# One decoder layer with a top-2 mixture of experts: in the second pipeline step, gate and up products before the row transposes

## What was changed

The row transposes of stage X become a local function. In step 1 (the second step) it is called behind the gate and up products of slot 0; in all other steps it is called where the transposes stood. The waits go along with the instructions that they guard, and no instruction is added or removed.

```diff
--- before.py
+++ after.py
@@ -609,10 +609,13 @@
                         n = min(P, FH - f * P)
                         mm = pe.transpose(vp[0:n, f * P:(f + 1) * P], hsb[:, f * P:f * P + n], idm)
                     mm.then_inc(s["m_hT"], 1)
-                if X:
+                def turn_rows():
                     pe.wait_ge(s["m_xg"], 16 * (k + 1))
                     wait_prev(pe, s["m_xlo"], k)
                     turn(t0[:], xn).then_inc(s["m_xT"], 1)
+                first = isinstance(k, int) and k == 1
+                if X and not first:
+                    turn_rows()
                 if M1:
                     pe.wait_ge(wlo_ok[0], 2 * need)
                     pe.wait_ge(wlo_ok[1], 2 * need)
@@ -625,6 +628,8 @@
                             w_lo = wexp[:, bass.ds(par1, 1), 1, a:a + FH].rearrange("p o n -> p (o n)")
                             mm = three(qk_ps[:, g, 0:FH], f, xnT_hi, xnT_lo, w_hi, w_lo, f == 0, f == KD - 1)
                     mm.then_inc(s["m_gu"], 1)
+                if first:
+                    turn_rows()
                 if M2:
                     pe.wait_ge(s["m_hlo"], k - 1)
                     wait_prev(pe, s["m_yok"], k - 2)
```

## The computation

```
scores = einsum('btd,ed->bte', x, Wg)
topk_s, topk_i = top_k(scores, 2)
probs = softmax(topk_s)
w = scatter of probs to the chosen experts
for e in range(8):
    h = silu(x @ W1[e].T) * (x @ W2[e].T)      # gate, up
    y = y + w[..., e:e+1] * (h @ W3[e].T)      # down
return x_in + y
```

## Baseline

| | |
|---|---|
| median of 3 runs | 688.82 us |
| profiled execution | 688.42 us, span 686.4 us |
| TensorE matmul busy | 599.2 us (87%) |
| VectorE / ScalarE / GpSimd busy | 66% / 53% / 38% |
| chain that ended last | TensorE 80%, issue 8%, VectorE 6%, DMA 2% |
| mean granted TensorE clock | 0.935 |
| indirect gathers of rows (GpSimd) | 38, 1002 ns mean on the engine |

### Profiler output for the unedited kernel

One profiled execution on the slowest core, in us unless ns is written; L12 is line 12 of the kernel. 1 busy time (PEld: TensorE's weight loads), 2 busy tenths in 40 slices (PEclk: granted clock), 3 DMA queues, 4 the chain that ended last, 5 costly groups with the idle time before them and its releaser, 6 DMA issues.

```text
span 686.4 us, 15373 instructions
## 1 busy us (share of the span) xinstructions
PE 599.2 (87%) x4588; PEld 517.6 (75%) x4589; DVE 452.8 (66%) x895; ACT 365.3 (53%) x843; POOL 260.1 (38%) x255
## 2 busy tenths in 40 slices
PE   3999999999999999999743246999999999999982
PEld 2777778887888887788532146999999999999971
DVE  4766989889898998888876981544444553535330
ACT  5658777888877788777854003333333341414210
POOL 1222313332313332213222132646565675656431
PEclk9999999999999999999975556999999999999995
DMA  9600111111111111112310401738374765654432
GB/s 324 252 2 2 47 47 63 45 51 47 51 60 62 35 60 48 47 64 106 148 62 36 155 17 31 204 71 215 76 206 83 200 151 138 150 141 76 80 58 31
DMA packets 24477, 64.21 MB, mean 94 GB/s; under 512 B 3056, under 2 KB 3056, under 8 KB 22384
## 3 DMA queue, kind: packets, MB, share of 16 engines
q1 hardware_dynamic: 16064, 43.96, 18.4%
q0 software_dynamic: 8368, 19.67, 15.1%
HBM read 45.00 MB, written 18.61 MB: 93 GB/s over the span
## 4 chain that ended last, share of the span: by engine, by line
PE 80%; issue 8%; DVE 6%; DMA 2%; POOL 1%; ACT 1%; POOLq 0%; SPq 0%; DVEq 0%; ACTq 0%
PE qk_ps L397 12%; PE qk_ps L398 11%; PE qk_ps L399 11%; PE t L403 7%; PE vp L397 4%; PE att L483 4%; PE vp L398 4%; PE vp L399 4%; PE att L398 3%; PE att L399 3%; PE att L397 3%; PE att L488 3%; PE att L475 3%; PE qk_ps L403 2%; PE att L494 2%
## 5 line engine op out<-in xcount | busy, mean ns | idle before, releaser
L397 PE MATMUL qk_ps<-wbig,xnT_hi 128*128 (+1 forms) x424 | 154.5, 364 | 8.6 <-issue 4.9
L398 PE MATMUL qk_ps<-wbig,xnT_hi 128*128 (+1 forms) x424 | 147.7, 348 | 0.0
L399 PE MATMUL qk_ps<-wbig,xnT_lo 128*128 (+1 forms) x424 | 147.6, 348 | 0.0
L397 PEld LDWEIGHTS qk_ps<-wbig,xnT_hi 128*128 128x128 f32 x424 | 81.3, 192 | 15.4 <-issue 11.5
L248 POOL TENSOR_TENSOR yT<-num,rden 128x512 f32<-128x512 f32 x16 | 20.6, 1289 | 174.2 <-issue 143.4
L399 PEld LDWEIGHTS qk_ps<-wbig,xnT_lo 128*128 128x128 f32 x424 | 81.0, 191 | 5.8
L398 PEld LDWEIGHTS qk_ps<-wbig,xnT_hi 128*128 128x128 f32 x424 | 81.4, 192 | 4.1
L657 ACT ACTIVATE scratch<-att,nb 128x128 f32<-128x128 f32 x256 | 73.4, 394 | 1.7 <-DVE nb L878 1.5
L835 ACT ACTIVATE kT<-qk_ps 128x352 f32<-128x352 f32 x37 | 17.2, 464 | 102.9 <-PE qk_ps L399 102.9
L1207 DVE TENSOR_TENSOR qT<-qk_ps,kT 128x352 f32<-128x352 f32 x37 | 19.4, 525 | 77.9 <-ACT kT L835 77.9
L307 POOL DMA_INDIRECT y_out<-o_sb,ids_out x37 | 59.0, 1594 | 6.1 <-issue 5.9
(11 more groups left out here) (189 smaller groups left out, 1424.2 us busy)
## 6 DMA issues: line engine op xcount, KB each, us to landing
wraw<-w_moe SPq DMA_DIRECT2D x16, 1088.0 KB, 5.3
vT<-ctxT SPq DMA_DIRECT2D x16, 256.0 KB, 2.7
ctx_rows<-ctx SPq DMA_DIRECT2D x16, 256.0 KB, 3.0
y_out<-xres SPq DMA_DIRECT2D x16, 256.0 KB, 2.1
x3n_rows<-x3n SPq DMA_DIRECT2D x16, 256.0 KB, 2.0
xres<-x SPq DMA_DIRECT2D x7, 512.0 KB, 10.5
scratch<-w_qkv SPq DMA_DIRECT2D x4, 512.0 KB, 6.8
scratch<-w_qkv SPq DMA_DIRECT2D x1, 1024.0 KB, 10.2
```

The source lines that it names most:

```text
L397: pe.matmul(dst, hi[:, k, :], w_hi, start=first, stop=False)
L398: pe.matmul(dst, hi[:, k, :], w_lo, start=False, stop=False)
L399: return pe.matmul(dst, lo[:, k, :], w_hi, start=False, stop=last)
```

## Expected

Where the change acts, two serial gathers were taken to bound the kernel, with TensorE idle beside them. Of 3.8 us gained, some 3.3 go into a new wait, leaving about 0.5: 688.5 us, from 686.8 to 691.0.

## Measured

Change in run time: +0.26%.

The changed kernel took 690.58 us (median of 18 runs, 689.03 to 691.74) against 688.76 us before (18 runs): ratio 1.0026, 95% interval 1.0019 to 1.0033. That is 1.8 us slower, a small loss, but clear of the noise. The profiled execution took 690.32 us, with a span of 688.3 us.

What follows compares the result with a forecast made beforehand.

Steps and rivals of the forecast that it cites:

- The start of slot 0's products: Slot 0's first gate product, at 418.19 before, would start at about 414.4, 3.8 us earlier.
- The gather as a new wait: Between slot 0's and slot 1's products: the gather of slot 2 comes after them, taking back some 3.3 us of 3.8.
- the time behind them: From slot 1's products on, TensorE sets the pace for 250 us and hands the shift on.
- The clock: TensorE nearly idle from 421.5 to 425.6: the clock could fall, making the gain of about 0.5 us uncertain.
- The prediction's strongest way to a loss: Clock at half for all 24 products of slot 1: 2.9 us more, less 0.5 gained, so about 691.2 us.
- That half: Slot 1's products: a clock fall for half of them costs 1.5 us.

Runs made afterwards that it cites:

- the second comparison: The changed kernel run again without an edit, against the kernel before on the chip of the other runs: 689.81 us against 687.51, ratio 1.0032.

## Looking back

### Why the prediction came out on the wrong side

The prediction gave 688.5 us as the likeliest time, a shade faster than before, and named a fall of the clock as the way to a loss. Its terms add up to 688.3 (688.8 less 0.5); the 0.2 more has no term behind it. The measured 690.58 us lies inside its range of 686.8 to 691.0, but on the other side: the kernel is 1.8 us slower. A slot below is one of the groups of 128 rows on which the expert pipeline works; slot 0 is the first.

**The main cause.** With slot 0's products first, the transposes of slot 1 come about 4 us later, counted from the transposes of slot 0 (9.2 us instead of 5.3). They free the only row buffer, so the gather of slot 2 (3.35 us) starts after them and no longer runs under the products. TensorE stands nearly idle until it lands, the granted clock falls to half as TensorE goes on, and about half of slot 1's 24 products take 0.29 us instead of 0.16: 5.51 us for the block in place of 3.93, 1.6 us lost. Three runs show it. With fifteen products that nothing reads put into the gap, and the gather no earlier, the clock stayed up, the block took 3.93 us and the kernel took 687.88 us against 689.81 for the change alone and 687.51 for the kernel before, on the same chip. With a second buffer for slot 1's rows, so that the gather ran under the products again, it took 685.77 us. With the old order and only the gather of slot 2 delayed it took 691.09 us, with the same gap, the same fall and a block of 5.18 us.

**The start of slot 0's products: right, oversized.** The prediction counted 3.8 us. The traces show 3.0 (first product 3.1 us after slot 0's transposes instead of 6.05). Some 0.5 of the difference is that TensorE's first weight load and product did not follow their last operand, `xnT_lo`, at once: the chain has 0.60 us of issue between the two, where 0.1 was counted. The rest is a reading: 418.19 was taken as the start of the first product before, and that is where the chain's piece begins, behind the transposes; in the timeline the product starts at 417.84.

**The gather as a new wait: right.** Of the 3.8 us the prediction let 3.3 us go back into the wait for slot 2's rows and slot 1's products start 0.5 us earlier than before. They started 0.4 us earlier in the first trace of the change and 0.5 in the second (14.64 and 14.47 us after slot 0's transposes, against 15.01). With the second row buffer, and so without that wait, they started at 12.40 us, 2.6 earlier. What the sum says of the time behind them holds too: from the end of slot 1's products to the issue of the last scatter both traces take 244.0 us (430.73 to 674.77 and 432.71 to 676.70), so the shift is handed on whole.

**The clock: the step that failed.** The sum took the clock through the gap at full speed, and the fall was one of several ways it could go. It fell in all three traces with this gap unfilled (both of the change, and the old order with the late gather), and in neither of the two runs that filled or removed it, nor in the kernel before, where TensorE's pauses between slot 0's and slot 1's products are 1.1 us and less. The evidence was there beforehand: at the end of the kernel the clock fell within about 3 us of TensorE's last product. The same trace holds a nearer case, which the prediction passed over. Before the last nine down products TensorE paused 2.27 us, and the clock fell at about 668.7, as it went on (a timeline row and a stretch of the kernel before):

```profile
668.83 0.79 PE L397 MATMUL att<-wbig,oT_hi 128*128 x1 [2.27 <-DVE oT_lo L1201]
```

```profile
668.00:670.00 2.00, 1.17 (x3) 0.98 (x4) 0.58 (x2) 0.00 (x0) 1.64 (x2) 0.67 0.02 4
```

Six of these products then came 0.43 us apart; in the other five traces the pause there was 1.6 to 2.0 us, the clock stayed up and they came 0.23 apart. This fall cost nothing: the last product ended at 672.7, and the work behind it waited until 673.5 for the scatter before to land. The prediction's strongest way to a loss was too large (2.9 us for all 24 products slow); half of them slow gave 1.6 us. That half was in the text as "1.5 us", but not in the sum: this is the term that the sum lacked. With it the sum reads 688.8 - 0.4 + 1.6 = 690.0 us, against 690.58 measured.

The Trainium skill, page "TensorE: Matmul & The Clock Gate", section "HAM oscillation — how this bites in real kernels", describes such a case in another kernel: a wait for a DMA between blocks of matmuls lets the clock be throttled, so that the next block starts slow. The traces here agree with that, with slot 1's block at 5.51 us after the gap and 3.93 with the gap filled.

**What stays open.** The two traces differ by 1.2 us from slot 0's transposes to the end of slot 1's products, and the medians by 1.8 (by 2.3 in the second comparison). That the two profiled spans differ by 1.9 us doesn't close this: the other 0.8 lies before slot 0's transposes (411.8 and 412.6 us), in work that the change doesn't touch, and the two traces of the changed kernel differ there by 0.7 themselves (412.6 and 413.2). These transposes started at 411.8 and 412.0 in the two traces with the old order and at 412.6 to 413.2 in the four with the new one; six traces can't tell whether that is chance.

Part of the rest may be the moment at which the clock rises during slot 0's products. It rose 2.5 to 6.1 us after the first of them in the six traces, with no relation to the edits that could be seen, and the 24 products took 6.4 us in the trace of the kernel before but 5.2 in the other trace with the old order. If 6.4 is on the long side for that order, the traces understate the loss. The other five traces fit this: set against the kernel before, each has a median that is 0.6 to 2.0 us worse than its stretch from slot 0's transposes to the end of slot 1's products. (With the fifteen products in the gap, for one, the stretch is 1.6 us shorter and the median 0.4 longer.) A cost of the new order elsewhere would fit the three kernels with that order as well, though not the one with the old order and the late gather, whose median is 1.3 us worse; no run separates the two.

### To carry to other kernels

Before moving work into a wait, ask which buffer the displaced work was about to free, and what starts when it does: an earlier start on one engine can be a later start for a transfer. Where the new idle time falls between two blocks of products, cost the block behind it at the half clock as well, and put that into the sum rather than beside it. The order pays once the buffer no longer ties the transfer to it: the same change with a second buffer gained 1.7 us (687.51 to 685.77) where alone it lost 2.3 on the same chip (689.81).

### What the hardware showed that was not expected

The granted clock did not drop during the idle time but at its end or just after: it read 1.00 through the wait of 424 to 426.5 us and fell at about 427.2, when TensorE was working again. In the second trace of the change it fell at about 427.8, after TensorE had gone on at 427.0, and in the old order with the late gather both came at 427.4. So the gap itself looks harmless in the clock column, and the price stands in the busy stretch behind it. The fall doesn't wait for work to return, though: at the end of the kernel before it came about 2.8 us after the last product (from 672.7 to about 675.5, by the mean of 0.88 in 674 to 676), with TensorE idle.

The moment at which the clock rises was not fixed by the kernel's work: in the four traces with the new order, whose work ahead is the same, full speed came 2.9 us after slot 0's first product in one and 6.1 in another, and with the old order 2.5 and 5.1. The Trainium skill, "TensorE: Matmul & The Clock Gate", section "What's actually happening", says that the number of slow matmuls varies from run to run of one kernel. The six traces here, of five kernels, fit that, with 5.2 to 6.9 us for the same 24 products; the two of one kernel, the change, both have 6.3. One trace of each kernel is therefore no ruler for a difference of half a microsecond.
